# Reordering three pieces of a fused attention and mixture-of-experts kernel: a norm on GpSimd, the lent-bank products on TensorE, the base of the places on VectorE

## What was changed

Three calls are moved in the engines' lists. On GpSimd `root_1` goes from the head of the slot to behind both normalisations, and what follows it (`apply_1`, then `bias_b`) comes one slot later. On TensorE `misc` goes ahead of `transposes_b`, and on VectorE `misc_first`, which reads some of its results, ahead of `pt_copy_b`. On VectorE `place_base`, which reads the rank product out of `tt`, goes to the head of the slot. No operation is added or taken away.

```diff
@@ TensorE
                 output_a(s - 2)
+                misc(s)
                 transposes_b(s - 1 - OFF_B, s)
                 for i in downs_in(s, 0):
                     down(i)
-                misc(s)
@@ VectorE
             for s in range(FIRST, LAST + 1):
+                place_base(s)
                 max_a(s)
...
                 extra(s - 1)
-                place_base(s)
                 index_f32(s, False)
...
                 list_row(s - 3, False)
+                misc_first(s)
                 pt_copy_b(s - 1 - OFF_B)
-                misc_first(s)
                 output_add(s - 2)
@@ GpSimd
             def bias_b(s):
                 for n, r in enumerate(LN1):
-                    if (g := at_slot(s, r + 1)) is None:
+                    if (g := at_slot(s, r + 2)) is None:
...
                 root_a(s)
-                root_1(s)
                 root_2(s)
...
                 normalise_a(s)
                 normalise_b(s - OFF_B)
-                apply_1(s)
+                apply_1(s - 1)
+                root_1(s)
                 bias_a(s)
                 bias_b(s)
```

## The program it belongs to

```python
x = x + xattn(_layernorm(x), ctx)            # softmax(q k^T / 8) v per head, then @ Wo + bo
h = layernorm(x, ln1_scale, ln1_shift)       # ffn block: first norm of the second stage
y = x + attention(h, wq, wk, wv, wo, bo)     # causal
h = layernorm(y, ln2_scale, ln2_shift)       # second norm
topk = top_k(h @ gate_w, 2)                  # softmax over the two gives the weights
moe = sum of weight * ((silu(h @ w1[e]) * (h @ w2[e])) @ w3[e])
x = x + (y + moe)
```

## The kernel as it stood

| what | value |
|---|---|
| time, median of 3 (lowest, highest) | 1035.74 us (1034.3, 1036.74) |
| the profiled execution's own time | 1037.0 us |
| its span in the profile | 1035.2 us |
| TensorE matmul busy | 851.4 us (82%) |
| VectorE busy | 704.7 us (68%) |
| ScalarE busy | 617.1 us (60%) |
| GpSimd busy | 603.5 us (58%) |
| chain that ended last, by engine | PE 44%, DVE 13%, POOL 12%, issue 11%, DMA queue 8%, ACT 8%, DMA 4% |
| mean granted TensorE clock | 0.937 of full speed |

### Its profile

One profiled execution on the slowest core, in us unless ns is written; L12 is line 12 of the kernel. 1 busy time (PEld: TensorE's weight loads), 2 busy tenths in 40 slices (PEclk: granted clock), 3 DMA queues, 4 the chain that ended last, 5 costly groups with the idle time before them and its releaser, 6 DMA issues.

```text
span 1035.2 us, 22741 instructions
## 1 busy us (share of the span) xinstructions
PE 851.4 (82%) x6596; PEld 680.3 (66%) x6596; DVE 704.7 (68%) x2028; ACT 617.1 (60%) x2722; POOL 603.5 (58%) x666
## 2 busy tenths in 40 slices
PE   4898898899889979979997999899978677766640
PEld 3677776677667767757775787778757566665540
DVE  4566577777677767767777888687777476766442
ACT  3676677777677767767775777677645344422210
POOL 2257367766857685777667666766384232645345
PEclk8899899999899989999998999899999899988985
DMA  9990300220031013002201241133144555777752
GB/s 290 288 256 1 112 22 9 65 73 17 12 96 49 14 37 92 22 19 63 67 24 47 87 128 53 52 95 114 49 122 150 173 166 166 205 212 203 209 165 61
DMA packets 125641, 105.77 MB, mean 102 GB/s; under 512 B 14736, under 2 KB 112272, under 8 KB 125520
## 3 DMA queue, kind: packets, MB, share of 16 engines
q1 hardware_dynamic: 121424, 95.92, 31.6%
q0 software_dynamic: 4096, 8.40, 2.7%
HBM read 61.68 MB, written 42.60 MB: 101 GB/s over the span
## 4 chain that ended last, share of the span: by engine, by line
PE 44%; DVE 13%; POOL 12%; issue 11%; SPq 8%; ACT 8%; DMA 4%; POOLq 0%; DVEq 0%
PE ps_tt L623 4%; PE ps_tt L596 4%; PE ps_sa L520 4%; PE ps_wo L636 3%; ACT p_a L905 3%; ACT p_b L916 3%; PE ps_sa L522 3%; PE ps_sa L521 3%; PE ps_ob L662 2%; DMA late_rows<-srt 2%; PE ps_oa L649 2%; PE ps_ga L520 2%; POOL srt L1602 2%; DVE pt_b L1063 2%; DVE nmax_a L1039 2%
## 5 line engine op out<-in xcount | busy, mean ns | idle before, releaser
L1526 POOL TENSOR_TENSOR p_a<-p_a,rden_a 128x512 f32<-128x512 f32 x128 | 133.3, 1041 | 214.4 <-DVE rden_a L1069 214.2
L916 ACT ACTIVATE p_b<-ps_sb,nmax_b 128x128 f32<-128x128 f32 x512 | 183.2, 391 | 26.5 <-DVE nmax_b L1046 26.5
L1533 POOL TENSOR_TENSOR p_b<-p_b,rden_b 128x512 f32<-128x512 f32 x128 | 133.3, 1042 | 100.0 <-DVE rden_b L1075 99.7
L905 ACT ACTIVATE p_a<-ps_sa,nmax_a 128x128 f32<-128x128 f32 x512 | 180.7, 370 | 3.4 <-DVE nmax_a L1039 2.9
L895 ACT ACTIVATE v_a<-ps_oa 128x256 f32<-128x256 f32 x128 | 49.2, 385 | 149.3 <-PE ps_oa L522 148.2
L916 ACT ACTIVATION_READ_ACCUMULATOR p_b<-ps_sb,nmax_b 128x1 f32 x512 | 118.4, 231 | 0.0
L1039 DVE TENSOR_REDUCE nmax_a<-ps_sa 128x4 f32<-128x512 f32 x128 | 87.8, 686 | 44.9 <-PE ps_sa L522 43.5
L1081 DVE TENSOR_TENSOR g_lo<-ps_ga,g_hi 128x512 fp32r<-128x512 f32 x128 | 88.1, 688 | 35.3 <-ACT g_hi L924 32.3
L1063 DVE COPY pt_b<-ps_tt 128x512 f32<-128x512 f32 x128 | 88.4, 691 | 28.5 <-PE ps_tt L623 26.4
L905 ACT ACTIVATION_READ_ACCUMULATOR p_a<-ps_sa,nmax_a 128x1 f32 x512 | 107.3, 210 | 0.0
L1055 DVE COPY pt_a<-ps_tt 128x512 f32<-128x512 f32 x128 | 87.8, 686 | 23.2 <-PE ps_tt L596 21.6
(11 more groups left out here) (209 smaller groups left out, 2209.0 us busy)
## 6 DMA issues: line engine op xcount, KB each, us to landing
late_wst<-in_w_moe SPq DMA_DIRECT2D x67, 384.0 KB, 3.5
srt<-zeros SPq DMA_DIRECT2D x16, 1024.0 KB, 9.3
kqs<-kq_hi SPq DMA_DIRECT2D x32, 256.0 KB, 2.4
wst<-in_w_moe SPq DMA_DIRECT2D x18, 384.0 KB, 3.2
q_stk<-kqs SPq DMA_DIRECT2D x64, 96.0 KB
k_diag<-kqs SPq DMA_DIRECT2D x128, 48.0 KB
late_rows<-srt SPq DMA_DIRECT2D x67, 64.0 KB, 2.4
srt<-late_eo SPq DMA_DIRECT2D x67, 64.0 KB, 2.8
```

Of the source, the lines that this page charges most:

```text
L905: a = act.activation(p_a[:, u % 2, h, :], sa[:, tok(h)], ACT.Exp, bias=nmax_a[:, u % 2, h:h + 1], accum_out=den_a[:, u % 2, h:h + 1])
L916: a = act.activation(p_b[:, w % 2, h, :], psb[:, tok(h)], ACT.Exp, bias=nmax_b[:, w % 2, h:h + 1], accum_out=den_b[:, w % 2, h:h + 1])
L1526: pool.tensor_tensor(p_a[:, u % 2], p_a[:, u % 2], rden_a[:, u % 2, :].unsqueeze(2).to_broadcast([P, Q4, P]), ALU.mult).then_inc(pna_done, 1)
L1533: pool.tensor_tensor(p_b[:, w % 2], p_b[:, w % 2], rden_b[:, w % 2, :].unsqueeze(2).to_broadcast([P, Q4, P]), ALU.mult).then_inc(pnb_done, 1)
```

## A guess before measuring

TensorE was taken as nearest to a bound in the loop of slots (82% busy, 44% of the chain). From 1035.7 us, minus 19 (norm), 8 (clock) and 6 (base), plus 15 (lent-bank products), came about 1017 us, range 1002 to 1031.

## Timing with the edit

The edit saved 1.4% of the run time.

The changed kernel took 1021.49 us (median of 4, 1018.92 to 1023.0) beside 1036.24 us for the kernel before in the same runs: a ratio of 0.9857, 95% interval 0.9829 to 0.9884, or 14.75 us less. The profiled execution's span is 1021.2 us (before 1035.2).

A forecast was written before the change was run, and what follows sets the result against it.

The forecast's parts named there:

- The norm: 19 us for the wait and 8 us for the clock: GpSimd's first norm behind the normalisations: about 19 us of TensorE's wait come back, and 8 us from the low clock afterwards.
- the seven meetings of the two norms: Every sixteenth slot, GpSimd's first norm delays the second; seven such meetings were taken to make TensorE's whole 23.4 us wait.
- The base: 6 us: VectorE placing the base first should remove most of the 8.0 us that the transposes wait for it: 6 us.
- The lent-bank products: 15 us lost, at 0.25 us for each of 60 slots: Products ahead of the second transposes delay transposes, copy and context and wait for exponentials: 0.25 us in about 60 slots, 15 us.
- the slack of VectorE and ScalarE: Some slack on these engines was to hold the lent-bank products' cost to 0.25 us each, against 0.39 us of products.
- Keys and queries: the earlier release of the bank pays for itself: For the keys' and queries' products, moved ahead too, the bank's earlier release about pays for the move; no net size.
- The way to the other side: 0.6 us for each of 64 products: TensorE has no slack in lent-bank slots: 38 us cost against 33 returned, about 1041 us; slower by over 0.2%: chance 0.09.

## Review

### Why the prediction was right in direction and too high in gain

Forecast were 1017 us (1002 to 1031), a gain of 18.7 us; measured were 1021.49 us against 1036.24, a gain of 14.75. The main cause of the measured outcome is the norm's move on GpSimd: the first norm goes behind both normalisations, the second norm starts earlier, and TensorE's wait for it goes away together with the lower clock behind it. It is worth 28.9 us by itself (1007.4 us). The base, which VectorE now reads first in the slot, adds 7.9 us, and the lent-bank order, which puts TensorE's smaller products ahead of the second transposes, gives 22 us of these back: the norm and the base without it took 999.53 us. Measured each alone, the norm's 28.9 us and the lent-bank order's 25.7 us, with the base's 7.9 us on top of the norm's move, would leave a gain of 11.1 us, so the parts add up to within 3.6 us. That the total came within 4.5 us of the forecast is in part luck: the two gains were larger than forecast (36.8 us for 33), and so was the cost (22 us for 15).

- **The norm: 19 us for the wait and 8 us for the clock.** Alone it brought 28.9 us. TensorE's wait for the second norm fell from 23.4 us to 6.1, that is by 17.3. The forecast had taken all of the 23.4 us for the seven meetings of the two norms; these had 20.0 us, and the other 3.4 us lay in four waits of slots without a first norm. In the loop the slots with both norms fell from 8.75 to 6.18 us, by 2.57 where 2.8 was forecast, and the slots behind them by 1.77 us, where 1.3 was forecast for the clock. The clock is seen in these windows of the kernel before: the idle stretch, the work behind it, and the time after (us busy, count, for TensorE's products, its weight loads, VectorE, ScalarE, GpSimd; then the granted clock as a share of full speed, DMA share, GB/s).

```profile
462.50:465.80 3.30, 0.00 (x0) 0.00 (x0) 0.86 (x3) 0.45 (x2) 3.19 (x6) 0.69 0.00 0
465.80:470.40 4.60, 4.53 (x15) 3.67 (x16) 1.57 (x3) 1.60 (x7) 3.91 (x5) 0.50 0.00 0
470.40:474.00 3.60, 3.60 (x36) 2.98 (x34) 2.66 (x9) 3.27 (x16) 1.89 (x2) 0.98 0.00 0
```

  After an idle stretch without a single product TensorE worked for 4.6 us at a granted clock of 0.50, that is 1.2 GHz, and then again at 0.98, close to the full 2.4. The changed kernel's same stretch:

```profile
455.20:464.00 8.80, 7.37 (x66) 5.25 (x62) 6.22 (x21) 6.53 (x28) 8.64 (x11) 1.00 0.00 0
```

  The clock stays at 1.00. The Trainium skill, "TensorE: Matmul & The Clock Gate", section "What's actually happening", states these two levels, the lower one for an idle array; the trace agrees, with 0.50 and 1.00. That the clock costs time is seen from block to block. In the first of the loop's six meetings the wait was 1.55 us and the clock behind it stayed at 1.00: there the slot behind took 5.32 us before and 5.31 with the norm's move alone. In the five others the clock fell to 0.50, and that slot became 1.3 to 2.7 us shorter with the norm's move.
- **What the reasoning on the norm left out.** It saw only the order of the two norms. With the second norm merely put first, and both still ahead of the normalisations, the slot of the meeting fell to 6.18 us too, and the clock stayed at 1.00 in it and in the slot behind. But the whole kernel gained only 10.4 us, and the slot behind fell by 0.50 us instead of 1.77: the first transposes then waited 7.3 us for GpSimd's normalisation. Followed in one such slot, that normalisation ended 3.36 us after the slot's start (464.51 and 461.15 us); in the kernel before it ended 0.54 us after it (466.72 and 466.18), as TensorE's wait for the second norm, the last of the two, had covered it as well. The first norm had to leave the normalisations' way too. The forecast did not count on that, and its size came out because the change does both: so far it is luck.
- **The base: 6 us.** Measured 7.9 us (1007.4 to 999.53 us). TensorE's wait of 8.0 us for the base is gone, and in the loop no other wait of TensorE grew by more than 0.9 us in its place.
- **The lent-bank products: 15 us lost, at 0.25 us for each of 60 slots. This is the step that failed, the mis-sized term.** It lost 22 us with the other two parts in place (1021.49 us against 999.53), and 25.7 us alone (1062.03 us). The direction and the mechanism were as told: the products had been filling the time in which the second transposes' copy is made, and ahead they wait for the exponentials. The failed step is the slack of VectorE and ScalarE that was to absorb more than half of each product. No slack is seen: beside the other two parts a slot with one such product, of 0.39 us, grew by 0.43 to 0.64 us at six of the loop's positions in sixteen, and by 0.96 at one (means over six blocks of sixteen slots). In a slot followed closely, which grew by 0.56 us, that is the 0.36 us that the product waits for the exponentials and the 0.20 us that the second context product then waits for the copy. The forecast read a wait of 0.21 us for the copy in the old order as the second context product's; it was that of its weight load, and the product itself followed without a listed wait:

```profile
456.61 0.43 PE L662 MATMUL ps_ob<-pt_b,v_b 128*32 128x128 f32 x8
```

  With VectorE's order put back the time was 1023.57 us, so it is TensorE's order. The Trainium skill, "TensorE: Matmul & The Clock Gate", section "Step-by-step: what each phase is for", states that products stay in program order and that only weight loads are pulled ahead; the trace agrees: in that slot the second transposes started at 449.10 us, behind the waiting product of 448.78, although the last of their inputs, the first copy, was done at 448.38.
- **Keys and queries: the earlier release of the bank pays for itself.** Beside norm and base, one of their two slots fell by 0.44 us and the other grew by 0.37: nothing in sum. With the lent-bank order alone it did not pay: the first of these slots grew by 0.57 us, and TensorE's wait for GpSimd, which makes a part of these products' input and had the first norm to do before, rose from 3.3 to 8.0 us.
- **The way to the other side: 0.6 us for each of 64 products.** The prediction named this as the strongest way to be wrong. The size was nearly right, 0.43 to 0.64 us for most of them. It did not turn the result, because fewer slots pay it, 42 of the loop's 60 (keys and queries paid nothing in sum, and the slots in which TensorE had waited for the second norm with no first norm ahead of it stayed at 6.14 us in the mean), and because the gains came in full.

TensorE's listed waits explain about 15 us of the 22: 16.6 us more for the exponentials at the lent-bank products and 11.6 for the second copy, less 7.4 for the first copy, 3.3 for the second norm and 2.5 for VectorE's reading of keys and queries. In the loop, which is 23.4 us longer, the listed waits grew by 13.2 us and TensorE's busy time by 10.6, with the same products; why they are recorded as busy for longer stays open.

### What to carry to other kernels

In an engine that works through its list in order, ask of a call that is moved forward what it will wait for and what it was hiding where it stood: here a short product in a copy's shadow caused no listed wait, and ahead of it the slot grew by 0.43 to 0.64 us. Where an engine off the critical path serves two consumers in one slot, the order goes by whose consumer sits idle first, and the work that nobody waits for goes last. A wait on TensorE can be worth more than its length: here the norm's move took away 17.3 us of waiting and brought 28.9 us, as the work behind the long waits had run at the lower clock.

### What the runs showed of the hardware that was not expected

GpSimd's power function on a tile of 128x4 took 1.02 to 1.06 us, as long as its multiplication of a 128x512 tile (1.03 to 1.06), and 0.71 to 0.78 us on 128x2; the small step of the norm is no small step on that engine. A second output product of 128x128 by 128x128 in float32 lengthened its slot by 0.1 to 0.24 us, ahead of the second transposes as well as behind them. In the kernel before, the granted clock fell to 0.50 at five waits of TensorE of 2.41 to 3.44 us in the loop and stayed at 1.00 behind one of 1.55 us.
